# A four-layer message-passing network: the last edge layer takes its softmax maxima tile by tile, and three node layers and edge layer 1 run in another order

## What was changed

- The last edge pass: the scans go over the four blocks at once, 16 lanes (block x head) of 128 edges, and nothing is handed from tile to tile. The block's first and last maximum are stored; after the last tile, scans over all blocks' ends give the true maxima, and the sums of each block's first and last row are rescaled, joined by matmuls and scattered.
- There too, `e0` is multiplied onto `edge_attr_16` once, in `prepare`, so two of the weight groups come out of TensorE already times `e0`; the linear part of the leaky relu comes out of TensorE as 4 more columns; ScalarE forms the gates; TensorE takes the logits and values ahead of the weights.
- Node layers 1 and 3 run their stages in another order, layer 3 with a second transpose buffer; in node layer 2 three of four blocks of `x3` move from ScalarE to VectorE.
- Edge layer 1 maps the four blocks of a tile and then sums the four blocks of the tile before; in all edge passes one VectorE instruction compares the four blocks with their `dst`.

```diff
+            sp.dma_start(features[:, :, :], pr.d["edge_attr_16"].rearrange("f (t e) -> t f e", e=STEP)).then_inc(sig["features"], 16)
+            sp.dma_start(e_0[:, :], pr.d["edge_0"]).then_inc(sig["features"], 16)
+                    sp.dma_start(tile_masks[:, j, h, :], mask[:, j * P:(j + 1) * P + 1]).then_inc(sig["rows_stored"], 16)
             sp.wait_ge(sig["zeros_made"], 2)
             sp.dma_start(pr.first.rearrange("(p r) c -> p (r c)", p=P), no_edge[:, :]).then_inc(sig["none_stored"], 16)
             for table, width in pr.sums:
...
+            sp.wait_ge(sig["scaled"], 1)
+            sp.dma_start(pr.scaled_16.rearrange("f (t e) -> t f e", e=STEP), features[:, :, :]).then_inc(sig["rows_stored"], 16)
...
+            dve.tensor_tensor(features[:, :, :], features[:, :, :], e_0[:, :].unsqueeze(1).to_broadcast([T, 16, STEP]), ALU.mult).then_inc(
+                sig["scaled"], 1)
...
-        for j in range(SUB):
-            ins = dve.tensor_scalar(self.sel[p][:, j, :], self.drow[p][:, 1 + j * P:1 + (j + 1) * P],
-                                    pr.dst_f[:, bass.ds(t * SUB + j, 1)], None, ALU.is_equal)
-        ins.then_inc(sig["sel_made"], 1)
+        dve.tensor_tensor(self.sel[p][:, :, :], self.drow[p][:, 1:1 + STEP].rearrange("p (j e) -> p j e", j=SUB),
+                          pr.dst_f[:, bass.ds(t * SUB, SUB)].unsqueeze(2).to_broadcast([P, SUB, P]), ALU.is_equal).then_inc(
+            sig["sel_made"], 1)
...
+            def map_step(t, p):
+                reach(pe, sig["products"], t + 1)
+                turn(t, p, 0)
...
                         turn(t, p, k + 1)
-                    if summing:
-                        sums(t - 1, 1 - p, k)
-                    if maps:
-                        linear(t, p, k)
-            rolled(pe, T, [(map_and_sum, 1, 1), (radial, 0)])
+                    linear(t, p, k)
+            def sum_step(t, p):
+                reach(pe, sig["scaled"], t + 1)
+                reach(pe, sig["sel_made"], t + 1)
+                for k in range(SUB):
+                    sums(t, p, k)
+            rolled(pe, T, [(map_step, 1), (sum_step, 2), (radial, 0)])
...
-            rolled(act, T, [(take_both, 1, 1), (sigmoid, 0)])
+            def take_step(t, p):
+                for k in range(SUB):
+                    take(t, p, k)
+            def take_sums(t, p):
+                for k in range(SUB):
+                    ec.take_out(act, t, p, k)
+            rolled(act, T, [(take_step, 1), (take_sums, 2), (sigmoid, 0)])
...
-            rolled(pe, T, [(turn_h, 0), (product_f, 3), (product_y, 0), (turn_x, 2)], 4)
+            rolled(pe, T, [(lambda t, p: product_f(t, p, (0, 1)), 3), (turn_h, 0), (lambda t, p: product_f(t, p, (2, 3)), 3),
+                           (turn_x, 2), (product_y, 0)], 4)
...
-            rolled(act, T, [(normalise, 2), (lambda t, p: h_turn.take(act, t, "y", t), 0), (take_f, 3),
-                            (lambda t, p: norm.root(act, t, p), 1), (lambda t, p: x_turn.take(act, t, "f_product", SUB * t), 2)], 4)
+            rolled(act, T, [(lambda t, p: take_f(t, p, (0, 1)), 3), (lambda t, p: h_turn.take(act, t, p, "y", t), 0),
+                            (lambda t, p: take_f(t, p, (2, 3)), 3), (lambda t, p: norm.root(act, t, p), 1),
+                            (lambda t, p: x_turn.take(act, t, p, "f_product", SUB * t), 2), (normalise, 1)], 4)
...
-            rolled(dve, T, [(add, 0), (base, 5), (lambda t, p: norm.make_bias(dve, t, p), 2), (residual, 1)], 4)
+            rolled(dve, T, [(add, 0), (residual, 1), (base, 4), (lambda t, p: norm.make_bias(dve, t, p), 1)], 4)
...
-                    ins = act.activation(x3[q][:, j, :], z[p][:, j, :], ACT.Identity, bias=bias[q][:, 0, j:j + 1],
-                                         scale=scale[q][:, 0, j:j + 1])
-                ins.then_inc(sig["x3"], 1)
+                act.activation(x3[q][:, 0, :], z[p][:, 0, :], ACT.Identity, bias=bias[q][:, 0, 0:1],
+                               scale=scale[q][:, 0, 0:1]).then_inc(sig["x3"], 1)
...
+            def rest_of_x3(t, p):
+                q = p % 2
+                reach(dve, sig[f"x3_stored{q}"], dma_count(t - 2, q, 16))
+                reach(dve, sig["bias"], t + 1)
+                for j in range(1, SUB):
+                    ins = dve.tensor_scalar(x3[q][:, j, :], z[p][:, j, :], scale[q][:, 0, j:j + 1], bias[q][:, 0, j:j + 1],
+                                            ALU.mult, ALU.add)
+                ins.then_inc(sig["x3_rest"], 1)
...
-            rolled(dve, T, [(step, 0, 2)], 4)
+            rolled(dve, T, [(step, 0, 2), (rest_of_x3, 3)], 4)
...
-        turn = Turn(pr, ctx, sig, "turn")
+        turn = Turn(pr, ctx, sig, "turn", 2)
...
-                reach_gate(pe, sig["turn_taken"], t, sig["pe_gate"])
-                turn.turn(pe, t, att[p % 2])
-            rolled(pe, T, [(product, 1), (turn_att, 0)], 4)
+                reach_gate(pe, sig["turn_taken"], t - 1, sig["pe_gate"])
+                turn.turn(pe, t, p, att[p % 2])
+            rolled(pe, T, [(turn_att, 0), (product, 1)], 4)
...
-            rolled(act, T, [(lambda t, p: norm.root(act, t, p), 2), (lambda t, p: turn.take(act, t, "y", t), 0), (normalise, 3)], 4)
+            rolled(act, T, [(lambda t, p: norm.root(act, t, p), 3), (lambda t, p: turn.take(act, t, p, "y", t - 1), 0), (normalise, 4)], 4)
...
-            rolled(dve, T, [(attend, 0), (lambda t, p: norm.make_bias(dve, t, p), 2), (residual, 1)], 4)
+            rolled(dve, T, [(attend, 0), (residual, 2), (lambda t, p: norm.make_bias(dve, t, p), 3)], 4)
...
                 sp.dma_start(feat[p][0:16, :], d["edge_attr_16"][:, bass.ds(t * STEP, STEP)]).then_inc(sig[f"feat_loaded{p}"], 16)
+                sp.dma_start(feat[p][32:48, :], pr.scaled_16[:, bass.ds(t * STEP, STEP)]).then_inc(sig[f"feat_loaded{p}"], 16)
...
-                reach(sp, sig["fall"], t - 1)
-                sp.dma_start(mask[p][:, :], pr.mask_rows[bass.ds(t, 1), :].to_broadcast([HEADS, STEP + 1])).then_inc(
-                    sig[f"mask_loaded{p}"], 16)
+                reach(sp, sig["top"], t - 1)
+                sp.dma_start(mask[p][:, :], pr.tile_masks[bass.ds(t * lanes, lanes), :]).then_inc(sig[f"mask_loaded{p}"], 16)
+            def store_top(t, p):
+                reach(sp, sig["sides"], t + 1)
+                sp.dma_start(pr.tops[bass.ds(t * lanes, lanes), :], sides[p][:, :]).then_inc(sig[f"top_stored{p}"], 16)
...
+            for p in range(2):
+                sp.wait_ge(sig[f"top_stored{p}"], 16 * (T // 2))
+            sp.dma_start(tops[:, :, :].rearrange("t a s -> t (a s)"), pr.tops.rearrange("(t a) s -> t (a s)", a=lanes)).then_inc(
+                sig["tops_loaded"], 16)
+            ec.load_firsts(sp)
+            last_rows = ec.sums[0:T * STEP, :].rearrange("(t p j) c -> t p (j c)", p=P, j=SUB)[:, P - 1, :]
+            sp.dma_start(lasts[:, :, :].rearrange("t j c -> t (j c)"), last_rows).then_inc(sig["lasts_loaded"], 16)
...
-                pe.matmul(ec.o_ps[k % 2][:, 0:width], ec.sel[p][:, j, :], weighted[p][:, j, :], start=True, stop=False)
-                ec.carry(pe, t, p, k, handed[p][:, :]).then_inc(sig["summed"], 1)
+                pe.matmul(ec.o_ps[0][:, 0:width], ec.sel[p][:, j, :], weighted[p][:, j, :], start=True, stop=True).then_inc(
+                    sig["summed"], 1)
...
+                pe.transpose(small_ps[0:lanes, 0:P], logits[p][:, :, :].rearrange("p j h -> p (j h)"), pr.ident[:, :]).then_inc(
+                    sig["logits_turned"], 1)
+            def turn_top(t, p):
+                reach(pe, sig["values_taken"], t + 2 if not isinstance(t, int) else min(t + 2, T))
+                reach_gate(pe, sig["top"], t + 1, sig["pe_gate"])
+                pe.transpose(small_ps[:, P:P + lanes], top[p][:, :], pr.ident[0:lanes, 0:lanes]).then_inc(sig["top_turned"], 1)
+            rolled(pe, T, [(turn_top, 4), (lambda t, p: heads_and_sums(t, p, (0, 1)), 4, 1), (turn_logits, 3),
+                           (lambda t, p: heads_and_sums(t, p, (2, 3)), 4, 1), (logits_values, 2), (weights, 1)])
...
-                    mm = pe.transpose(small_ps[0:HEADS, j * P:(j + 1) * P], logits[p][:, j, :], pr.ident[:, :])
-                mm.then_inc(sig["logits_turned"], 1)
...
-            rolled(pe, T, [(turn_top, 4), (heads_and_sums, 4, 1), (turn_logits, 3), (weights, 1), (logits_values, 2)])
+                    mm = pe.matmul(wh_ps[0:T, i, 0:width], pr.joins[:, j, i, :], ec.firsts[:, j, :], start=j == 0, stop=j == SUB - 1)
+            mm.then_inc(sig["rest"], 1)
...
             def exponentials(t, p):
                 reach(act, sig["below"], t + 1)
-                reach(act, sig["weighted"], t - 1)
-                act.activation(ex[p][:, :, :], below[:, :, :], ACT.Exp).then_inc(sig["ex"], 1)
-                reach(act, sig["top_turned"], t + 1)
-                reach(act, sig["handed"], t - 1)
-                act.activation(shrink[p][:, :], small_ps[0:1, 32:36], ACT.Exp).then_inc(sig["shrink"], 1)
```

(129 more changed lines are left out.)

331 lines of the change are left out of this document (172 added, 159 removed).

## The computation

```python
x = _layernorm(x + L0(x, ...))   # tensor product of node[src] with edge features, segment sum, gates
x = _layernorm(x + L1(x, ...))   # edge map with a sigmoid radial factor, segment sum, node map
x = _layernorm(x + L2(x, ...))   # tensor product, segment mean, node maps
x = _layernorm(x + L3(x, ...))   # attention over the edges of a node:
    msg = (norm(node) @ W_src)[src] + (norm(node) @ W_dst)[dst]
    w1 = rbf @ W_rbf                                   # rbf = edge_attr_16
    m1 = tensor_product(msg, y0, y1, w1)               # y0 = e0, y1 = e1..e3 of edge_attr_4
    a = sum(leaky_relu(m1_s @ W_alpha) * alpha_dot)    # 4 heads
    ex = exp(a - segment_max(a, dst)[dst])
    den = segment_sum(ex, dst)
    val = gated(m1 @ W_val)
    m2 = tensor_product(val, y0, y1, w2)
    out = node + segment_sum(ex / den[dst] * (m2 @ W_vlin), dst) @ W_p
```

## Baseline

| | |
|---|---|
| median of 3 runs | 7457.0 us |
| the profiled execution's own time | 7461.34 us, span 7459.5 us |
| mean granted TensorE clock | 0.825 of full |
| TensorE busy | 5479.8 us (73%) |
| VectorE busy | 5333.7 us (72%) |
| GpSimd busy | 3991.5 us (54%) |
| ScalarE busy | 3697.1 us (50%) |

### Its profile

The page is one execution under the profiler, slowest core; times in us unless marked ns, Lnnn a source line. Parts: engine busy times, 40 slices in busy tenths (PEclk is TensorE's granted clock), DMA queues, the critical chain, the costliest instruction groups (busy, mean ns, idle before and its releaser), DMA issues. The chain is left out here.

```text
span 7459.5 us, 148017 instructions
## 1 busy us (share of the span) xinstructions
PE 5479.8 (73%) x35088; PEld 5064.0 (68%) x35088; DVE 5333.7 (72%) x19242; ACT 3697.1 (50%) x9415; POOL 3991.5 (54%) x4011
## 2 busy tenths in 40 slices
PE   4438999444588677777999466657888888886777
PEld 3438999444488677776998455557777777776776
DVE  1117888699777545444777566659999999997766
ACT  0004555588655366665555599943333333333444
POOL 6775555576566554443665455544444444443665
PEclk6559999656699889998999777778888888887666
DMA  6754555588656455554555577732222222222655
GB/s 129 127 108 128 149 149 150 165 235 233 173 161 164 127 142 150 149 150 123 161 162 157 155 222 222 222 89 68 69 67 68 68 69 67 68 69 74 168 166 151
DMA packets 821348, 1021.04 MB, mean 137 GB/s; under 512 B 232903, under 2 KB 534568, under 8 KB 821150
## 3 DMA queue, kind: packets, MB, share of 16 engines
q1 hardware_dynamic: 623742, 690.26, 32.7%
q0 software_dynamic: 183424, 297.90, 16.8%
q10 hardware_dynamic: 14112, 32.12, 1.4%
HBM read 625.20 MB, written 394.59 MB: 137 GB/s over the span
## 5 line engine op out<-in xcount | busy, mean ns | idle before, releaser
L494 POOL DMA_INDIRECT n_s_rows<-sums,n_s_idx x1568 | 1563.5, 997 | 1152.9 <-DMA n_s_idx<-first 738.8
L381 POOL DMA_INDIRECT l_e_g<-table_a,l_e_gidx x1176 | 1213.7, 1032 | 1437.6 <-DVE l_rows L1918 576.8
L1852 ACT ACTIVATE l_turned<-l_turn_ps 128x384 f32<-128x384 f32 x784 | 371.0, 489 | 934.9 <-PE l_turn_ps L1771 928.6
L429 ACT ACTIVATE l_e_out<-l_e_sums 128x192 f32<-128x192 f32 (+3 forms) x1568 | 487.4, 311 | 333.0 <-PE l_e_sums L421 138.5
L684 PEld LDWEIGHTS l_m_ps<-l_w,l_turned 128*128 128x128 f32 x3920 | 522.5, 191 | 47.8 <-ACT l_turned L732 41.7
L684 PE MATMUL l_m_ps<-l_w,l_turned 128*128 128x96 f32 (+2 forms) x3920 | 553.8, 272 | 1.2
L732 ACT ACTIVATE l_turned<-l_turn_ps 128x384 f32<-128x384 f32 (+1 forms) x784 | 323.6, 436 | 440.1 <-PE l_turn_ps L677 439.3
L1771 PE MATMUL l_turn_ps<-ident,l_tp_msg 128*128 128x128 f32 x2352 | 433.7, 310 | 132.8 <-DVE l_tp_msg L547 110.8
L381 POOL DMA_INDIRECT l_e_g<-table_x,l_e_gidx x392 | 384.4, 981 | 193.8 <-issue 106.1
L381 POOL DMA_INDIRECT l_e_g<-table_c,l_e_gidx x392 | 400.8, 1022 | 129.4 <-issue 129.4
L1104 PE MATMUL n_acc_a<-n_w,n_xa 128*128 128x160 f32 x784 | 224.4, 461 | 332.5 <-DMA n_xb<-in_xT_narrow 327.6
(11 more groups left out here) (264 smaller groups left out, 18081.3 us busy)
## 6 DMA issues: line engine op xcount, KB each, us to landing
l_e_drow<-in_dst_rows SPq DMA_DIRECT2D x392, 257.0 KB, 3.8
table_x<-n_x SPq DMA_DIRECT2D x196, 320.0 KB, 4.0
n_x<-table_x SPq DMA_DIRECT2D x196, 320.0 KB, 3.9
table_a<-n_f SPq DMA_DIRECT2D x196, 320.0 KB, 2.8
sums<-l_e_out SPq DMA_DIRECT2D x98, 384.0 KB
sums<-l_e_out SPq DMA_DIRECT2D x98, 328.0 KB
sums<-l_e_out SPq DMA_DIRECT2D x98, 324.0 KB
table_a<-p_h ACTq DMA_DIRECT2D x98, 320.0 KB, 8.9
```

What stands on the lines that cost most here:

```text
L381: pool.indirect_dma_start(out=self.rows_in[k][p][:, j, 0:D], out_offset=None, in_=table, in_offset=bass.IndirectOffsetOnAxis(ap=self.gathe ...
L429: act.activation(self.out[p][:, j, 0:self.width], self.o_ps[k % 2][:, 0:self.width], ACT.Copy).then_inc(self.sig["out_ready"], 1)
L494: pool.indirect_dma_start(out=self.rows[p][:, j, :], out_offset=None, in_=self.sums, in_offset=bass.IndirectOffsetOnAxis(ap=self.idx[p][:, ...
L1852: act.activation(turned[k % 2][:, :], turn_ps[k % 2][:, 0:3 * P], ACT.Copy).then_inc(sig["turn_taken"], 1)
```

## Forecast, written ahead of the run

VectorE was taken to set the pace in the last edge pass, where the change acts most. Terms of -330, -80, -90, -55, -40 and +20 summed to -575 us, giving 6,880 us, range 6,700 to 7,080.

## Measured

The kernel now needs 7.9% less time.

The changed kernel takes 6871.56 us (median of 4 runs, 6856.11 to 6886.36), against 7458.32 us before (4 runs, 7450.11 to 7475.18): a ratio of 0.9208, with a 95% interval of 0.919 to 0.9226, or 586.8 us less. The forecast was 6,880 us. The total fell where it was put, but several of its terms did not: the table compares them pass by pass.

What follows compares the result with a forecast made beforehand.

Steps and rivals of the forecast that it cites:

- forecast -90 us: Node layer 1: reordering shortens waits, guessed at 90 us, with TensorE busy 153.05 and ScalarE 129.43 of 200 us.
- forecast -330 us: Last edge pass: 3.7 us for each of 98 tiles, 360 us less, and about 30 us back for the join.
- the 15.5 us a tile: Last edge pass: predicted tile time, from 19.2 us, made of 14.0 us VectorE work and some 1.5 us waiting.
- the wait of 1.5 us for the weights: Last edge pass: VectorE should wait some 1.5 us a tile because the weights now come behind the logits.
- 14.0 us a tile: Last edge pass: VectorE work left after 4.2 us of savings from about 18.2 us a tile.
- 13 us a tile: Last edge pass: TensorE falls from 15.5 to about 13 us, losing carry matmuls and most small transposes.
- forecast -40 us: Edge layer 1: the change gains 40 us of the pass's TensorE idle time.
- forecast -80 us: Node layer 2: moving three of four x3 instructions from ScalarE to VectorE saves about 0.8 us x 98 tiles.
- 0.8 us of their 1.5: Node layer 2: about 0.8 us a tile saved by moving three ScalarE x3 instructions of 514 ns.
- forecast -55 and +20: Node layer 3 gains 55 us from the second transpose buffer; preparation loses about 20 us as GpSimd's scatters await scaled features.
- forecast 0: Edge layer 2: no gain or loss forecast; the prediction's sum has no term for this pass.
- The case that the forecast named against itself: Serial TensorE-VectorE waits eat the last edge pass's saving; node layers 1 and 3 lengthen 0.5 us a tile: about 7,605 us; slower 0.03.

## Looking back

### Why the total was right and its parts were not

**The main cause of the 587 us is the new order of TensorE's and ScalarE's work in node layer 1, worth 285 of the 290 us that this pass gained, about half of the whole.** With the lists of these two engines alone put back the kernel took 7162.3 us instead of 6871.6, and the pass 888.5 us instead of 603.8; it had been 893.4 before. The rest comes from the last edge pass (179 us), node layer 2 (112) and node layer 3 (81), less 46 us lost in edge layer 1, 21 in preparation and 18 in edge layer 2.

**Node layer 1: forecast -90 us, as a guess, measured -290. The step that failed is this term's size.** The forecast saw that no engine was full (TensorE 153.05 and ScalarE 129.43 of 200 us) but did not follow the waits round. (In a tile of this pass h is the node's row plus its gathered sums, y the mapped h, x the normalised result and f the product of x for the next layer.) The timeline before holds a ring of 8.26 us, a chain of waits that comes back to where it began one tile later: ScalarE's copies of x's transposes, its normalisation, its copies of h's, its copies of f, then TensorE's second half of f, y, and the next x's transposes, behind which ScalarE had waited 1.92 us. Each of the two engines waited in it for the other. What a new order can win is the distance from the ring to the fullest engine's work: TensorE was busy 612 us for 91 tiles, 6.7 us of 8.8 a tile, so that about 200 us were there to be read. The other 90 came with a fall of TensorE's busy time itself: after the change it is busy 530 of 530 us at 5.7 us a tile. The clock (0.94 before, 1.00 after) is a part of this, but not all of it, as with x's transposes behind y TensorE was busy 6.2 us a tile at 1.00. With x's transposes alone put back behind y the pass took 792.6 us (+189), with f alone in one piece again 707.4 us (+104); with VectorE's order alone put back it took 604.5 us (+1). The largest wait in the list before, 285 us of VectorE for the norm's scale, was no part of the ring: in the tile read there the bias made from this scale was ready at 3111.05 us, and the normalisation that takes it started at 3113.64. The normalisation itself stands in the ring, at the same place of ScalarE's running order before and after, behind the copies of x's transposes.

In the ring, y's matmuls had their last input at 3108.10 us and ran at 3109.78, behind the product of f that stood ahead of them. The Trainium skill's page "PSUM — Partial Sum Buffer", section "Engine vs sequencer instructions", states that matmuls start and complete in program order and that ScalarE's queue is strictly first in, first out; by that rule the order of a list is a dependence of its own, and the trace agrees with its 1.68 us between the two times.

**The last edge pass: forecast -330 us, measured -179. The step that failed is the 15.5 us a tile, and in it the wait of 1.5 us for the weights.** A tile took 17.07 us. VectorE's work is 0.5 us of the miss: 14.0 us a tile were forecast and 14.5 measured (1190.33 / 82). The two scans cost 0.4 us each as estimated, and the end of the pass with the join grew by about 26 us against 30 (97 tiles, from the first scan to the last, took 1855.0 us before and 1652.7 after; 98 such tiles leave 66 of the pass's 1940.4 us and 92 of its 1761.7). VectorE's idle time is the other 1.1 us: 2.6 us a tile, 171.2 / 82 = 2.1 of them for TensorE's weights and logits, where 1.5 were forecast. TensorE was put at 13 us a tile and was busy 14.7, at a mean clock of 0.82. What was left out is what its own gap does. It idles 2.0 us a tile for VectorE's messages, and in many tiles the granted clock then falls from 1.00 to 0.50 (2.4 to 1.2 GHz), for 4 us in one place and 12 in another. With six matmuls that nothing reads put into the gap of each tile, the clock stayed at 1.00, TensorE was busy 13.4 us with the added work included, VectorE no longer waited for it, a tile took 14.8 us, the pass 1542.0 us and the kernel 6658.5 us: 213 us faster for added work, and 398 us less than before in this pass. So the forecast's 15.5 us was within reach of the new order, and the clock took it away; the wait of 1.5 us was wrong either way, 2.1 us with the clock halved and nothing without.

That the clock follows what TensorE has just done is what the Trainium skill's page "TensorE: Matmul & The Clock Gate" says in its section "Part 1: The HAM clock gate (the "warmup" mystery)": "the default state is throttled, and activity releases the throttle." The trace agrees: the clock fell from 1.00 to 0.50 behind the 4 us from 5424 us on, with 1.39 us of matmuls in them, and stood at 1.00 again from 5438 us on, behind matmuls that had run almost without a break since 5428.

**Edge layer 1: forecast -40 us, measured +46.5. This step had the wrong sign.** The forecast took TensorE's idle time as something that mapping first and summing later would use up. It does the reverse: the sums of the tile before had stood between a block's transposes and its mapping, and covered ScalarE's copy. Grouped by kind, the first mapping of a tile waits for that copy (58.1 us in 93 tiles), TensorE's busy time grows from 5.0 to 5.6 us a tile for as many matmuls (the clock was 0.99 before and 1.00 after), and VectorE waits 166.8 us for the mapping, where it waited 69.3 in 92 tiles before. With the old order alone put back the kernel took 6822.9 us, 48.7 us less, and the pass 621.7 us. One selection instruction in place of four was kept in that run, so it is not at fault.

**Node layer 2: forecast -80 us, measured -112.** The sign held, and the term was too small. Three instructions of 514 ns a tile were moved, and 0.8 us of their 1.5 taken without a reason; measured are 7.45 - 6.24 = 1.2 (700 us for 94 tiles, 580 for 93). ScalarE lost 1.3 us of work a tile (651.74 / 94 - 527.46 / 93), and VectorE's old wait of 193.1 us for ScalarE's x, 2.1 us a tile, is gone; no run put the three blocks back alone. VectorE is now the fullest engine, with 557.69 of 580 us.

**Node layer 3 and preparation: forecast -55 and +20, measured -81 and +21.** For layer 3 the share of the second transpose buffer and that of the new order were not taken apart. In preparation GpSimd's first scatter starts at 41.0 us where it started at 24.4, since it waits for a VectorE instruction (on `dst_f`) that now stands behind a wait of 7.6 us for `e0` to arrive and the 8.7 us of scaling the edge features by it. These 16.7 us are most of the 20.6; the scatters need the place in VectorE's list and not, as the forecast had it, the scaled features.

**Edge layer 2: forecast 0, measured +18.** Only its selection instruction changed. In the six other kernels measured here, which leave this pass as it is after the change, it took 657.0 to 668.5 us, against 651.1 in the one profile before; so 6 to 18 us are lost. Edge layer 0, with the same change, lost nothing (-0.7). The cause stays open and was not tried.

**So the sum was right by cancellation, which is luck.** The node passes gave 258 us more than forecast (200, 32 and 26), and the last edge pass (151), edge layer 1 (87) and edge layer 2 (18) gave 256 us less. The case that the forecast named against itself had serial waits eat up the whole saving of the last edge pass and the new orders lengthen the rings of node layers 1 and 3: the first came half true, with the clock as its cause, and both node passes grew shorter.

### What to carry to other kernels

Where no engine is full, follow one tile round the timeline until it meets itself, and compare that ring with the fullest engine's busy time a tile: the difference shows about what an order of the lists can win (here 2.1 us a tile could be read, and 3.0 came), and putting work that is ready ahead of a product that isn't, here x's transposes ahead of y, can be most of it. Between a transpose and the matmul that needs its copy, keep work of another tile; a list grouped by kind loses that cover. Before trying another place for a stage, write out the running order over two steps: a stage moved from the head of a step to the end of the step before, with one lag less, has not moved. When a change leaves TensorE a gap of a microsecond or two in each tile, read the granted clock over a few microseconds around the gap before using matmul durations of another stretch, and try what a few spare matmuls in the gap do.

### What the runs showed of the hardware that was not expected

- With a gap of about 2 us a tile, in tiles of 15 to 17 us, the granted clock fell from 1.00 to 0.50 again and again, and it stayed there for 4 us (5430 to 5434) and 12 us (5446 to 5458). Not each gap did it: TensorE was busy 2.73 of 4 us from 5408 to 5412 us, and the clock stayed at 1.00 in the next 16 us.
- Six matmuls of 128 columns in that gap, whose results nothing reads, made the whole kernel 213 us faster (6871.6 to 6658.5 us), or 2.2 us for each of 98 tiles.
